# Layer 0's second half of the tokens: from every expert on every row to two experts a token on sorted rows

## What was changed

Half 0 of layer 0 stays as it was (8 units, now `k.dense0`). Half 1 goes through `TopTwoExperts`, a subclass of layer 1's `RoutedExperts`: every token's row is scattered twice (once for each chosen expert) into 15 blocks of 128 rows, each block takes 4 plain f32 up products, one Gelu over 128x512 and 4 down products, the results are stored in groups of 4 blocks, and 8 indirect DMAs gather them. The softmax weights of half 1 are worked out in layer 1's attention, where the two gathered rows of each token are also added to x; the normalization of half 1 moves behind that.

```diff
-MAXBLOCKS = HALF + E - 1
+MAXBLOCKS = 2 * HALF + E - 1
...
+class TopTwoExperts(RoutedExperts):
+    TAKEN, HALVES, ADDS = 2, (1,), 2 * HALF
...
+    def act_step(self, act, n):
+        k, sh = self.k, self.sh
+        self.act_rowsT(act, *self.block(n))
+        act.wait_ge(sh.s_up, self.U0 + n + 1)
+        k.nc.scalar.activation(k.hexp[:, n % self.HS, :], k.ps[:, self.UPS[n % len(self.UPS)], :], ACT.Gelu).then_inc(sh.s_h, 1)
+
+    def dve_add(self, dve, half):
+        k, sh = self.k, self.sh
+        self.router.dve_gates(dve, half)
+        dve.wait_ge(sh.s_g, self.moved(half))
+        for taken in range(self.TAKEN):
+            wait(dve, sh.s_x, self.A0 + HALF * taken)
+            for t in range(HALF):
+                x = k.X[:, HALF * half + t, :]
+                k.nc.vector.scalar_tensor_tensor(x, self.gathered(half, taken, t), k.gates[:, taken, HALF * half + t:HALF * half + t + 1], x,
+                                                 ALU.mult, ALU.add).then_inc(sh.s_x, 1)
...
     (TensorE)
-    pe_experts(k, pe, f0, N_F0 + 1, N_A1, lambda: a0.pe_out(pe, B - 1))
-    a1.pe_qk(pe, 0)
-    f0.pe_down(pe, 2 * E - 1)
+    for u in range(1, E):
+        k.dense0.pe_up(pe, u)
+        if u == 1:
+            a0.pe_out(pe, B - 1)
+        elif u == 3:
+            rt.pe(pe, 0, 1, N_F0 + 1, 7)
+        k.dense0.pe_down(pe, u - 1)
+        if u == 2:
+            norm.pe(pe, N_F0 + 1, TR)
+        elif u == 3:
+            f0.pe_ranks(pe, 1, 7)
+    last = f0.BLOCKS + f0.LAG - 1
+    for n in range(last + 1):
+        if n == last:
+            a1.pe_qk(pe, 0)
+        f0.pe_step(pe, n)
+        if n == 0:
+            k.dense0.pe_down(pe, E - 1)
+            f0.read(pe, 1)
+        elif n == 6:
+            norm.pe(pe, N_A1, TR)
...
     (VectorE, attention of layer 1)
-    if layer == 1:
-        norm.dve_stats(dve, own, before.ready)
...
-            if (b, j) == (0, 2) and layer == 2:
+            if (b, j) == (0, 2):
                 before.dve_add(dve, 1)
                 norm.dve_stats(dve, own, before.ready)
-            elif (b, j) == (0, 4) and layer == 2:
-                norm.dve_xh(dve, own)
-            elif (b, j) == (0, 0) and layer == 1:
+            elif (b, j) == (0, 3 if layer == 1 else 4):
                 norm.dve_xh(dve, own)
...
     (GpSimd)
+    for u in range(k.dense0.RING, E):
+        k.dense0.pool_split(pool, u)
+        if u >= E - 3 and u < E - 1:
+            f0.pool_scatter(pool, 1, u - E + 3)
+    norm.pool(pool, N_A1)
+    pool_attention12(k, pool, a1, N_A1 + 1, N_F1, f0)
...
     (SyncE)
-    for u in range(f0.UNITS):
-        f0.sp_load(sp, u)
+    for u in range(E):
+        k.dense0.sp_load(sp, u)
+        if u == E - 2:
+            f0.sp_weights(sp, 1, 0)
+    f0.sp_rows(sp, 1)
+    for c in range(1, f0.BLOCKS):
+        f0.sp_weights(sp, 1, c)
+        if c > 5 and c % 4 == 1:
+            f0.sp_store(sp, 1, c // 4 - 2)
     k.setup.sp_wa2(sp, W1, W2)
+    f0.sp_store(sp, 1, 2)
+    f0.sp_store(sp, 1, 3)
```

More of the change, by code:

```diff
@@ L751, in dve_steps @@
         lg, pr, mx, ix, ixf, comb, oh, sm = (a[:, ts] for a in (k.lg, k.pr, k.mx, k.ix, k.ixf, k.comb, k.oh, k.sm))
+        chosen = layer == 0 and half == 1
         bias = {0: "rb0", 1: "br1"}.get(layer)
@@ L819, in dve_steps, with dve_gates, step, stepped @@
         v.tensor_tensor(comb, comb, sm.unsqueeze(2).to_broadcast([P, HALF, E]), ALU.mult).then_inc(self.s_c, 1)
+    def dve_gates(self, dve, half):
+        k, v = self.k, self.k.nc.vector
+        ts = slice(HALF * half, HALF * half + HALF)
+        lg, pr, sm, oh = k.lg[:, ts], k.pr[:, ts], k.sm[:, ts], k.oh[:, ts]
+        def step(i):
+            i.then_inc(self.s_step, 1)
+            self.steps += 1
+        def stepped():
+            dve.wait_ge(self.s_step, self.steps)
+        self.exps += 1
+        dve.wait_ge(self.s_e, self.exps)
+        step(v.tensor_reduce(sm, pr, AX, ALU.add))
+        step(v.tensor_tensor(lg, pr, oh, ALU.mult))
+        stepped()
+        step(v.reciprocal(k.gates[:, 0, ts], sm))
+        step(v.tensor_reduce(k.gates[:, 1, ts], lg, AX, ALU.add))
+        stepped()
+        step(v.tensor_tensor(k.gates[:, 1, ts], k.gates[:, 1, ts], k.gates[:, 0, ts], ALU.mult))
+        stepped()
     def dve_gate(self, dve, half):
@@ L930, in pe_up @@
     def pe_up(self, pe, u, fs=range(FC)):
-        k, half = self.k, u // E
-        cols = slice(half * 512, half * 512 + 512)
+        k = self.k
+        cols = slice(0, 512)
         _, low, high = self.slot(u)
-        if u % E == 0:
-            self.split.ready(pe, 2 * self.layer + half)
+        if u == 0:
+            self.split.ready(pe, 0)
         pe.wait_ge(self.s_ws, u + 1)
@@ L1001, in __init__ @@
         s = lambda n: k.sem(f"re_{n}")
-        self.loads, self.halves, self.blocks, self.products = [0] * max(self.SLOTS.values()), 0, 0, 0
+        self.loads, self.halves, self.blocks, self.products = [0] * self.SLOTS, 0, 0, 0
+        self.groups, self.moves, self.adds = 0, 0, 0
         self.s_zero, self.s_rank, self.s_dve = s("cleared"), s("ranks"), s("dispatch_steps")
         self.s_sc, self.s_xb, self.s_tr, self.s_xbT = s("scattered"), s("rows_loaded"), s("rows_T"), s("rows_T_out")
-        self.s_w = [s(f"w{j}") for j in range(max(self.SLOTS.values()))]
+        self.s_w = [s(f"w{j}") for j in range(self.SLOTS)]
         self.s_up, self.s_gate, self.s_h, self.s_dn, self.s_y = s("up"), s("gate"), s("h"), s("down"), s("y_out")
@@ L1028 @@
 class RoutedExperts:
+    TAKEN, HALVES, ADDS = 1, (0, 1), 1
     LAG = 2
@@ L1044, in __init__, with at, steps, group @@
         self.k, self.layer, self.sh, self.norm, self.router, self.slots, self.bias2 = k, layer, shared, norm, router, slots, bias2
-        n = self.BLOCKS = HALF + experts - 1
-        self.GROUPS = ((0, 4), (4, 8), (8, n))
-        self.SLOTS = len(slots)
+        n = self.BLOCKS = HALF * self.TAKEN + experts - 1
+        self.GROUPS = [(a, min(a + 4, n)) for a in range(0, n, 4)]
+        self.SLOTS, self.MOVES = len(slots), HALF * self.TAKEN
         self.H0, self.N0, self.U0, self.W0 = shared.halves, shared.blocks, shared.products, list(shared.loads)
[L1049 to L1052, removed]
-            shared.loads[m % self.SLOTS] += 1
+        self.G0, self.M0, self.A0 = shared.groups, shared.moves, shared.adds
+        self.xb, self.xbT = k.xb, [k.xbT[:, a * P:b * P] for a, b in self.GROUPS]
+        halves = len(self.HALVES)
+        shared.halves += halves
+        shared.blocks += halves * n
+        shared.products += halves * n * (2 if layer == 3 else 1)
+        shared.groups += halves * len(self.GROUPS)
+        shared.moves += halves * self.MOVES
+        shared.adds += halves * self.ADDS
+        for m in range(halves * n):
+            shared.loads[m % self.SLOTS] += 1
+    def at(self, half):
+        return self.HALVES.index(half)
+    def steps(self, half):
+        return self.STEPS * (self.H0 + self.at(half))
+    def group(self, half, g):
+        return self.G0 + len(self.GROUPS) * self.at(half) + g
+    def moved(self, half):
+        return 16 * (self.M0 + self.MOVES * (self.at(half) + 1))
     def number(self, half, c):
-        return self.BLOCKS * half + c
+        return self.BLOCKS * self.at(half) + c
+    def block(self, n):
+        return self.HALVES[n // self.BLOCKS], n % self.BLOCKS
     def slot(self, n):
@@ L1149, in sp_weights @@
         if c == 0:
-            sp.wait_ge(sh.s_dve, self.STEPS * (self.H0 + half) + self.OWNER)
+            sp.wait_ge(sh.s_dve, self.steps(half) + self.OWNER)
         e = sp.value_load(k.owner[0:1, half, c:c + 1], min_val=0, max_val=E - 1)
-        if n >= self.SLOTS:
-            sp.wait_ge(sh.s_dn, self.N0 + n - self.SLOTS + 1)
+        wait(sp, sh.s_dn, self.N0 + n - self.SLOTS + 1)
         w = k.d[f"wf{self.layer}"]
@@ L1187, in pe_up @@
         n = self.number(half, c)
-        g = [a <= c < b for a, b in self.GROUPS].index(True)
-        pe.wait_ge(sh.s_xbT, len(self.GROUPS) * (self.H0 + half) + g + 1)
+        g = c // 4
+        pe.wait_ge(sh.s_xbT, self.group(half, g) + 1)
         self.loaded(pe, n)
-        wait(pe, sh.s_h, n - len(self.UPS) + 1)
+        wait(pe, sh.s_h, self.N0 + n - len(self.UPS) + 1)
         for f in range(FC):
             mm = k.nc.tensor.matmul(k.ps[:, self.UPS[n % len(self.UPS)], f * P:(f + 1) * P], self.slot(n)[:, f * P:(f + 1) * P],
-                                    k.xbT[:, c * P:(c + 1) * P], start=True, stop=True)
+                                    self.xbT[g][:, c % 4 * P:(c % 4 + 1) * P], start=True, stop=True)
         mm.then_inc(sh.s_up, 1)
@@ L1210, in pe_step @@
     def pe_step(self, pe, n):
-        half, c = n // self.BLOCKS, n % self.BLOCKS
-        if half < 2:
+        if n < self.BLOCKS * len(self.HALVES):
+            half, c = self.block(n)
             for g, (a, b) in enumerate(self.GROUPS):
@@ L1218, in pe_step @@
         if n >= self.LAG:
```

(141 more changed lines are left out.)

156 lines of the change are left out of this document (66 added, 90 removed).

## The program it belongs to

```python
def _L0_ffn_ref(x, router_w, router_b, expert_up, expert_down):   # 8 experts, 128 -> 512 -> 128
    x_flat = x.reshape(-1, D)
    logits = x_flat @ router_w + router_b
    probs = jax.nn.softmax(logits, axis=-1)
    top_w, top_idx = jax.lax.top_k(probs, TOP_K)                  # TOP_K = 2
    comb = jnp.sum(top_w[..., None] * jax.nn.one_hot(top_idx, E, dtype=x.dtype), axis=1)
    output = jnp.zeros_like(x_flat)
    for e in range(E):
        h = jax.nn.gelu(x_flat @ expert_up[e].T, approximate=False)
        out_e = h @ expert_down[e].T
        output = output + comb[:, e:e + 1] * out_e
    return output.reshape(B, S, D)
...
x = x + _L0_xattn_ref(_layernorm(x), ...)
x = x + _L0_ffn_ref(_layernorm(x), ...)
x = x + _L1_xattn_ref(ctx_1024, _layernorm(x), ...)
x = x + _L1_ffn_ref(_layernorm(x), ...)      # one expert a token
```

## Baseline

| | |
|---|---|
| time, median of 3 runs | 1101.77 us (1094.46 to 1101.96) |
| time of the profiled execution | 1098.15 us |
| its span | 1096.0 us, mean granted clock 0.933 |
| PE / DVE / ACT / POOL busy | 935.6 / 658.6 / 486.7 / 248.5 us |
| chain that ended last | PE 53%, DVE 27%, ACT 9% |
| DMA | 64.98 MB, mean 59 GB/s |

### One profiled run, no edit

The page is one execution under the profiler, slowest core; times in us unless marked ns, Lnnn a source line. Parts: engine busy times, 40 slices in busy tenths (PEclk is TensorE's granted clock), DMA queues, the critical chain, the costliest instruction groups (busy, mean ns, idle before and its releaser), DMA issues.

```text
span 1096.0 us, 16743 instructions
## 1 busy us (share of the span) xinstructions
PE 935.6 (85%) x5719; PEld 705.1 (64%) x5726; DVE 658.6 (60%) x2655; ACT 486.7 (44%) x1191; POOL 248.5 (23%) x279
## 2 busy tenths in 40 slices
PE   3465558999999979888998998889997999987998
PEld 1333336999666558845555554768886888864896
DVE  2999994322666653278585858687706566156434
ACT  2555544434465645556565757342432314322321
POOL 4454660333000011210001210613134011012111
PEclk9567778999999989999999999999998999976999
DMA  7100000223000037740000000001102000001793
GB/s 247 57 1 1 1 1 20 78 78 106 1 1 2 1 133 229 239 170 1 1 1 1 2 1 1 1 1 58 47 13 77 1 20 20 1 29 45 244 336 106
DMA packets 30339, 64.98 MB, mean 59 GB/s; under 512 B 2728, under 2 KB 18992, under 8 KB 29360
## 3 DMA queue, kind: packets, MB, share of 16 engines
q1 hardware_dynamic: 28208, 59.69, 16.0%
q0 software_dynamic: 1024, 2.10, 0.6%
q10 hardware_dynamic: 1024, 2.14, 0.5%
HBM read 58.15 MB, written 5.77 MB: 58 GB/s over the span
## 4 chain that ended last, share of the span: by engine, by line
PE 53%; DVE 27%; ACT 9%; issue 5%; DMA 3%; POOL 2%; SPq 0%; POOLq 0%; DVEq 0%; ACTq 0%
PE ps L891 16%; ACT a_probs L1619 6%; PE ps L951 5%; PE ps L2043 5%; DVE a_w L647 3%; DVE a_negmax L1670 3%; PE ps L1565 2%; PE ps L1470 2%; PE ps L1585 2%; PE ps L1206 2%; DVE a_top L644 2%; DVE a_top L651 2%; PE ps L1365 2%; PE ps L1487 2%; PE ps L1533 2%
## 5 line engine op out<-in xcount | busy, mean ns | idle before, releaser
L1619 ACT ACTIVATE a_probs<-ps,a_negmax 128x320 f32<-128x320 f32 x192 | 99.1, 523 | 74.5 <-DVE a_negmax L1670 72.3
L1670 DVE TENSOR_REDUCE a_negmax<-ps 128x2 f32<-128x640 f32 x96 | 77.6, 822 | 25.2 <-PE ps L1533 18.2
L1533 PE MATMUL ps<-a_k,a_q 64*128 64x320 f32 x384 | 72.5, 478 | 16.2 <-ACT a_probs L1619 16.1
L2055 ACT ACTIVATE f_h<-ps,vecs_sb 128x512 f32<-128x512 f32 x64 | 44.1, 689 | 88.1 <-PE ps L891 87.8
L1687 DVE TENSOR_SCALAR a_probs<-a_probs,a_sums 128x320 f32<-128x320 f32 x192 | 67.4, 393 | 3.4
L1550 PE MATMUL ps<-consts_sb,a_probs 128*128 128x128 f32 x384 | 58.5, 282 | 7.2 <-ACT a_probsT L1627 6.7
L1533 PEld LDWEIGHTS ps<-a_k,a_q 64*128 64x128 f32 x384 | 30.9, 187 | 49.7 <-ACT a_probs L1619 42.2
L2160 DVE SCALAR_TENSOR_TENSOR x_res<-ps,r_comb,x_res 128x128 f32<-128x128 f32 x64 | 18.0, 343 | 74.3 <-PE ps L2043 74.3
L1550 PEld LDWEIGHTS ps<-consts_sb,a_probs 128*128 128x128 f32 x384 | 43.7, 143 | 29.0 <-ACT a_probsT L1627 24.1
L201 POOL TENSOR_SCALAR r<-mv 128x4 f32<-128x4 f32 x16 | 3.2, 201 | 260.7 <-DVE mv L192 260.5
L1627 ACT ACTIVATE a_probsT<-ps 128x512 f32<-128x512 f32 x96 | 52.0, 601 | 20.7 <-PE ps L1552 20.6
(11 more groups left out here) (310 smaller groups left out, 2315.4 us busy)
## 6 DMA issues: line engine op xcount, KB each, us to landing
wf_sb<-wf_dram SPq DMA_DIRECT2D x24, 512.0 KB, 3.4
ws_sb<-wf_dram SPq DMA_DIRECT2D x16, 768.0 KB, 4.9
ws_sb<-wf_dram SPq DMA_DIRECT2D x22, 514.0 KB, 5.2
ws_sb<-ws_dram SPq DMA_DIRECT2D x4, 1024.0 KB, 6.2
wa_sb<-wf_dram SPq DMA_DIRECT2D x5, 768.0 KB, 4.9
routed_y<-wf_sb SPq DMA_DIRECT2D x8, 256.0 KB, 5.1
ws_sb<-ws_dram SPq DMA_DIRECT2D x4, 512.0 KB, 5.9
routed_x<-f_w_high SPq DMA_DIRECT2D x2, 704.0 KB, 11.6
```

The lines of the kernel that those rows point to most:

```text
L1533: k.nc.tensor.matmul(k.ps[:, m, 0:self.KEYS], k.aq[64 * hh:64 * hh + 64, j, qt * P:(qt + 1) * P], self.keys(hh, j), start=True, stop=True) ...
L1619: k.nc.scalar.activation(k.ap[:, slot, :], k.ps[:, m, 0:self.KEYS], ACT.Exp, bias=k.anm[:, slot:slot + 1], scale=1.0, accum_out=k.asm[:, s ...
L1670: v.tensor_reduce(k.anm[:, slot:slot + 2], k.ps[:, banks, 0:self.KEYS], AX, ALU.max, negate=True).then_inc(self.s_mx, 2)
L2055: m = a(k.h[:, half, f, :], src, ACT.Gelu, bias=v("up_b", 4 * FC, e * FC + f), scale=1.0)
```

## On the chip

The edit saved 0.52% of the run time.

Over 20 runs each, the changed kernel takes 1093.72 us (1089.07 to 1097.23) and the kernel before 1099.79 us: 6.07 us less, ratio 0.9948, 95% interval 0.9931 to 0.9965. The profiled execution of the changed kernel took 1095.34 us, its span is 1093.5 us, the granted clock 0.927.

The account below looks back on a forecast made before the run. Layer 0's dense units were taken as bound by TensorE. Layer 1's scores start 12 to 13 us sooner, about 7 us go back in its attention, net 6 us: 1096 us, range 1086 to 1105.

Parts of the forecast that it names:

- the likeliest class: Whole kernel's time: within 1% of the kernel before, chance 0.65; faster by over 1% 0.25, slower 0.10.
- 49 us of dense units go: Layer 0, half 1: eight dense units at about 6.2 us each hold TensorE about 49 us, all on the path.
- 36 us of blocks: Layer 0, half 1: the 15 blocks replacing the dense units take 2.4 us each, 36 us in all.
- 3 us of waiting: Layer 0, half 1: waiting for the sorted rows, their transposes and the copy adds some 3 us.
- the last down product: End of layer 0: it takes about 1 us, no longer a whole unit's 3.7.
- 12 to 13 us sooner: Layer 1's first scores, at 287.33 us before, start 12 to 13 us sooner.
- About 7 us go back: Layer 1's attention: TensorE's projections of batch 1 wait about 7 us for inputs behind gather, add and normalization.
- The rival, 1112 us: Rows late behind scatters and weight loads, gathers ending after VectorE wants them: 8 us more each, 1112 us; no separate chance.

## Looking back

### Why the prediction was right, and where its terms were off

**The main cause of the measured outcome.** The change makes the kernel 6.07 us faster (1093.72 us for 1099.79, ratio 0.9948). It wins some 16 us ahead of layer 1's attention, because 15 blocks of 128 sorted rows keep TensorE for less time than 8 experts on all 512 rows: from layer 0's first down products to layer 1's first scores it is 87.30 us instead of 103.17. Some 9 us of that it gives back within batch 0 of that attention (40.33 us instead of 31.31 from the first scores to batch 0's add). TensorE idles 7.04 us before batch 1's projections, since GpSimd puts batch 1's inputs in place only after the gathers and after the normalization of half 1, which waits for VectorE's adds; and behind the hole the projections run at a lowered clock, 8.25 us instead of 5.20. These are 10.1 us; 1.07 of them came back, because batch 0's work ahead of the hole took 16.77 us from the first scores, where it took 17.84 before.

**The forecast: 6 us faster, 1096 us.** Right in sign and size. The measured median, 1093.72 us, lies in the range of 1086 to 1105, and the likeliest class (within 1%) came out.

**"49 us of dense units go, 36 us of blocks and 3 us of waiting come, and the last down product takes 1 us instead of 3.7: 12 to 13 us sooner."** The mechanism was right, the size too small: the first scores start 15.97 us sooner (271.36 for 287.33). The mis-sized term is the pace of the blocks, taken as 2.4 us from layer 1's blocks, which have routing work of the other half between them. The 15 blocks start over 32.2 us (229.65 to 261.86), of which 3.57 are the last dense unit's down products, so 28.6 / 14 = 2.05 us a block, 30.7 us in all; without waits the profile has 1.79 (two groups of 0.89). The 3 us of waiting came out about right: the blocks and all that belongs to them held the path for 33.9 us (43.04 from the first row transposes to the first scores, less 3.57 for the last dense unit, 5.10 for layer 1's projections and 0.44 for transposes that the kernel before has too), 3.2 more than 15 times the pace, of which 1.3 lie between the first row transposes and the first up products (228.32 to 229.65). The dense units took 6.35 us each, 51 us instead of 49.

Two errors went the other way. The 2.7 us of the last down product were counted twice: eight whole units already hold its 3.7 us, and fifteen whole blocks the 1 us. And half 0's units became 1.2 us longer than before, for which the forecast had nothing (44.26 us instead of 43.03 from the first down products to the end of the last but one unit's); the small products that number half 1's rows by expert and a wait for GpSimd, which had the scatters to issue, stand among them. So the sum is 51 less 34 less 1.2, close to 16, and not 49 less 39 plus 2.7.

That weights do not bound the blocks was shown by loading half of them for ten blocks: the stretch from the blocks' first up products to layer 1's projections shortened by 3.5 us only, from 34.96 to 31.46.

**"About 7 us go back, because batch 1's inputs stand behind the gather, the add and the normalization."** Right, and to the tenth by some luck: the idle time is 7.04 us and ends with GpSimd's copy. VectorE's part took 4.2 us instead of 5, but TensorE had run out of work 0.9 us before VectorE began. The trace agrees with the path step by step: VectorE reaches the gates at 288.99 us, ends the statistics at 293.15, GpSimd ends the copies of the inputs at 295.12, TensorE starts at 295.17. Taking the statistics and normalization to that place in the kernel before, without sorted rows, gathers or adds, made it slower (1102.29 us against 1097.1; ratio over all runs 1.0038, interval 1.0019 to 1.0057) with a 3.96 us hole at the same copy. Moving the copy ahead of the gathers took this wait away and brought that stretch from 40.33 to 34.81 us (the kernel to 1089.08 us, ratio 0.9923, interval 0.9892 to 0.9953); moving the adds behind batch 1's keys (VectorE's copies of its first projections) as well brought it to 30.46 and the whole kernel to 1085.17 us against 1097.1 (ratio over all runs 0.9869). So it was the order of GpSimd's and VectorE's lists, not the gathered bytes or the adds themselves, that cost the 9 us.

The Trainium skill (PSUM — Partial Sum Buffer, section Engine vs sequencer instructions) calls the queues of ScalarE, VectorE and GpSimd strict FIFO. By that rule the copy could not overtake the gathers; the traces agree, the copy ran at 294.54 us behind them and at 276.67 when it stood ahead.

**What the prediction missed: the clock behind the hole.** It priced the wait alone. TensorE's granted clock was 0.72 in the 7 us of the hole and 0.65 in the 9 us behind it: it was 1.00 up to 291 us, 0.50 (1.2 GHz, the lower of its two levels) from 292 to 301 and 1.00 again from 302. The projections of batch 1 took 3.05 us more than before (8.25 for 5.20). This is read from one execution of each kernel. The error has the opposite sign to the one ahead of the attention and is near it in size, so it is luck that the sum came out so close: 16 less 9 instead of 12.7 less 7.

The Trainium skill (TensorE: Matmul & The Clock Gate, section Part 1: The HAM clock gate) says that the array's clock knows two levels and falls back when the engine idles. The trace agrees: the row that took 0.81 us before took 1.44 behind the hole.

**The rival, 1112 us: rows late behind scatters and weight loads, gathers late for VectorE.** Neither came. The rows' transposes follow the dense units at once, and the gathers were issued by 283.62 us, more than 5 us before VectorE's gates; with the copy ahead of them they started 3.6 us later and still nothing waited for them.

**What stays open.** The traces show more won than the clocked times do. With batch 1's inputs ahead of the gathers, the time from layer 0's first down products to batch 0's add is 12.9 us less than before (121.63 for 134.48), and the timed ratio says 8.4 (0.0077 of 1097.1), by its interval at most 11.8. The untouched part of the traces, from the end of layer 2's attention to the end, took 404.6 us in the profiled execution of the kernel before (691.4 to 1096.0) and 408.7 in that of the change (684.8 to 1093.5). Two executions of the same code differ by this much there, so a lead seen in one trace cannot be followed to the end of the kernel to better than some 4 us; whether a part of each lead is lost there every time was not tried.

With the copy ahead of the gathers and the adds behind the keys, the profiled execution lost 4.5 us of its lead at layer 1's first blocks: from batch 3's add to VectorE's next add to x it is 22.42 us, where the change has 17.96. The granted clock there was 0.61, and 1.00 in the change, although TensorE had waited as long at the same transposes just before (1.86 and 1.85 us). The stretch and the wait, first of that kernel, then of the change:

```profile
387.00:400.00 13.00, 10.57 (x52) 10.38 (x53) 4.13 (x29) 5.13 (x15) 1.23 (x2) 0.61 0.04 7
390.58 1.11 PE L226 MATMUL ps<-consts_sb,xhat 128*128 128x128 f32 x4 [1.86 <-DVE xhat L217]
...
399.00:412.00 13.00, 10.51 (x102) 10.31 (x103) 6.51 (x42) 7.49 (x23) 1.23 (x2) 1.00 0.26 82
402.64 0.66 PE L226 MATMUL ps<-consts_sb,xhat 128*128 128x128 f32 x4 [1.85 <-DVE xhat L217]
```

Why the clock fell in the one and not in the other was not tried.

### What to carry to other kernels

When work is taken off a stage, read what follows in the program order of every engine, also of the ones that look idle: a short copy (0.62 us) placed behind a long chain it doesn't depend on, and adds placed ahead of keys that don't need them, cost 7 us of TensorE and 3 more of clock, over half of what the new algorithm had won. Put what the next stage waits for ahead of what only a later stage needs: here that was worth a further 6 to 9 us (by the medians 0.9945 to 0.9891 of the time before, by the ratios over all runs 0.9948 to 0.9869) without touching the arithmetic. For a fixed number of blocks, take the pace from the block's own product rows and add the other work between them separately, rather than dividing the length of a mixed stage by its blocks. And when a sum counts whole units, the last unit's tail is already in it.

### What the runs showed of the hardware

A hole of 7.04 us, and also one of 3.96 us, was followed by products at little more than half speed: a pair of projection products took 1.44 us behind either hole and 0.81 us without one. With a hole of 2.6 us the next four records of projections still ran nearly as fast (1.34 us, 1.24 without a hole), but the stretch of 9 us after it had a granted clock of 0.81; without a hole it was 1.00. So these idle gaps of TensorE in front of dense work cost more than their length: 3.05 us more for the one of 7.04 us (8.25 for 5.20), 1.68 more for the one of 3.96 (6.88 for 5.20). The price is no fixed function of the gap: behind a wait of 1.86 us, with the copy ahead and the adds behind the keys, the clock was 0.50 from 390 to 400 us, and behind one of 1.85 us at the same row of the changed kernel it stayed 1.00.

Eight indirect DMAs of 128 rows take GpSimd 9.8 us to issue (273.79 to 283.62), 0.94 to 1.08 us each with 0.30 between them, and no other row of GpSimd stands between them.
